# Four chained attention blocks on eight cores: picks from 32 rows, another order at the start, one-head layers tile by tile

### What is the reference?

```python
def L0(x, ctx):   # causal self keys and context keys in one softmax, 16 heads
    q, k, v = split(_ln(x, g1, be1) @ w_qkv + b_qkv); kc, vc = split(ctx @ w_ckv + b_ckv)
    x = x + softmax(q @ cat(k, kc).T * scale + mask) @ cat(v, vc)
    return x + gelu(_ln(_ln(x, g2, be2), gf, bf) @ w1 + b1) @ w2 + b2
def L1(x, ctx):   # self attention, cross attention, gated feed-forward; 16 heads
    x = attention(ln32(x), ln32(x)) + x; x = attention(ln32(x), ctx) + x
    return geglu_ff(ln32(x)) + x
def L2(x, y):     # one head
    x = layernorm(attention_block(x, x) + x, g_d, b_d)     # attention_block ends in a layernorm too
    x = layernorm(attention_block(x, y) + x, g_d, b_d)
    h = gelu(gelu(x @ f0_w + f0_b) @ f1_w + f1_b)
    return layernorm(h + x, g_d, b_d)
def L3(left, right):   # one head
    return softmax(left @ Wq @ (right @ Wk).T * d ** -0.5) @ (right @ Wv) + left
```

### What does the change do?

- Picks: instead of 0/1 matrices of 128 rows, one for each pair of heads (3 x 8 x 128 columns on each side), one of 32 rows repeated in the four row strips (3 x 2 x 128 columns). Each group's products take 32 rows of `parts` at the strip's `tile_position`. The matrices are cleared and filled on VectorE (before: cleared on GpSimd, filled on ScalarE) and lie in `late`.
- Start: jobs get other dependencies and load times, so the queues are in another order; the query bias is scaled on ScalarE; the later weights and broadcasts wait for the first ones to land; 6 and 10 filler products are added.
- One-head layers: each job for both tiles becomes one job for each tile, with its own bank from the rotating three; the fillers there are fewer (before 11, 11, 8 and single ones); the ScalarE tables are fetched after `pt` of block 2's second attention and after `h2`; the store is split in two.

The diff, cut to its core (`qd`, `own`, `pt`, `pv`, `h1`, `h2`, `turn`, `bias` and the second halves of the norms are split by tile in the same way as `Sd`):

```diff
-    return job[0] in ("PV", "nm", "vc") or job[0] == "ST" and job[2] == "B"
+    return job[0] in ("PV", "nm", "vc", "sel") or job[0] == "ST" and job[2] == "B"
...
-    add(("v_ones",), None, [("DVE", 1.8)], [])
-    add(("selz",), None, [("POOL", 2.8)], [])
-    add(("sels",), None, [act(256, 7)], [("selz",)])
-    for key, time, after in ((("k", CAUSAL, 1), 0.9, None), (("k", SELF, 0), 0.9, ("nm", 0)), (("kc", 1), 0.6, ("nm", 0))):
+    add(("v_ones",), None, [("DVE", 1.8)], [("hat", 0, 0)])
+    add(("sels",), None, [("DVE", 2.0)], [])
...
+        if hf:
+            jobs[("stats", 0, hf)][2].append(("hat", 0, 0))
+            jobs[n][2].append(("sel", "k", CAUSAL, 0, 0))
...
+        add(("v", CAUSAL, hf), "R", [mm(P, 2), dve(HT)], [("turn", 0, hf), ("load", "bc0"), ("v_ones",),
+                                                          None if hf else ("sel", "k", CAUSAL, 0, 0)])
...
-        picks_f = [b[:, 0:3 * PAIRS * P // 2] for b in (hid0.rearrange("p f m t -> p (f m t)"),
-                                                       late.rearrange("p a t -> p (a t)"))]
-        picks = [b.bitcast(BF16).rearrange("p (k pr m) -> p k pr m", k=3, pr=PAIRS) for b in picks_f]
+
+
+        picks = late[:, 0, 0:2 * 3 * 2 * P // 2].bitcast(BF16).rearrange("p (s k i m) -> p s k i m", s=2, k=3, i=2)
+        ident32 = sb("ident32", [P, KB], BF16)
...
+        KEPT_BUSY_EARLY = {("sel", "q", CAUSAL, 0, 0): 10}
+
+        def pe_keep_busy_early(pe, n):
+
+            for _ in range(n):
+                pe.matmul(bank("B")[:, 0:512].rearrange("p (a t) -> p a t", t=P), identb[:, :],
+                          identb[:, :].unsqueeze(1).to_broadcast([P, 4, P]), start=True, stop=True)
...
+            r = slice(KB * g, KB * g + KB)
             for i in range(2):
                 for term in range(3):
-                    mm = pe.matmul(ps[:, i * n:(i + 1) * n], picks[0 if key[0] == "q" else 1][:, term, 2 * g + i, :],
-                                   parts[:, o, term, 0:n], start=(term == 0), stop=(term == 2))
+                    mm = pe.matmul(ps[:, i * n:(i + 1) * n], picks[r, 0 if key[0] == "q" else 1, term, i, :],
+                                   parts[r, o, term, 0:n], start=(term == 0), stop=(term == 2),
+                                   tile_position=(KB * g, 0))
...
         def pe_one_head_scores(pe, job):
-            a = job[1]
-            await_taken(pe, ("qd", a))
+            _, a, t = job
+            await_taken(pe, ("qd", a, t))
             for key in ([("kd", hf) for hf in range(HALVES)] if a == "m" else [("kx", a)]):
                 await_taken(pe, key)
             ps = claim(pe, job)
-            for t in range(OT):
-                mm = pe.matmul(ps[:, t * T:t * T + KEYS[a]], qd[:, t * P:(t + 1) * P], one_head_keys(a)[:, :],
-                               start=True, stop=True)
-                mm.then_inc(fills(job) if t == OT - 1 else tile_scored, 1)
+            pe.matmul(ps[:, 0:KEYS[a]], qd[:, own(t)], one_head_keys(a)[:, :], start=True, stop=True)\
+              .then_inc(fills(job), 1)
...
-        KEPT_BUSY = {("turn", 8, 0): 11, ("turn", 9, 0): 11, ("turn", 10, 0): 8, ("pv", "m"): 1, ("pt", "c"): 2,
-                     ("pv", "c"): 1, ("Sd", "c"): 1, ("pt", "d"): 2, ("pv", "d"): 1, ("Sd", "d"): 1, ("qd", "c"): 1,
-                     ("qd", "d"): 1, ("h1",): 1, ("h2",): 1}
+        KEPT_BUSY = {("turn", 8, 0): 6, ("turn", 9, 0): 6, ("turn", 10, 0): 4}
...
             pe.wait_ge(consts, 5)
+            pe_keep_busy_early(pe, 6)
             for job in ORDER["PE"]:
...
-        TABLE_AFTER = {2: ACT.Gelu, 9: ACT.Gelu, 10: ACT.Exp}
+        TABLE_AFTER = {("pt", "c"): ACT.Gelu, ("h2",): ACT.Exp}
...
+        def act_fetch_for_next(act, job):
+
+            if job[0:-1] in TABLE_AFTER and all(ORDER["ACT"].index(job) >= ORDER["ACT"].index((*job[0:-1], t))
+                                                for t in range(OT)):
+                act_fetch(act, TABLE_AFTER[job[0:-1]])
...
+                b = at_col["L0_xattn_b_qkv"]
+                act.mul(colx[:, 0:1], ps[:, b:b + 1], HEAD_SCALE[CAUSAL]).then_inc(q_bias_ready, 1)
...
-            elif what == "sels":
-                act.wait_ge(consts, 5)
-                act.wait_ge(picks_cleared, 2)
-                src = identb.rearrange("p (h r) -> p h r", r=DH)
-                for side, slots in enumerate((Q_SLOTS, K_SLOTS)):
-                    rows_of = picks[side].rearrange("p k pr (par m) -> p k (pr par) m", par=2)
-                    for term in range(3):
-                        for k in slots[term]:
-                            i = act.copy(rows_of[:, term, :, NEG + k:NEG + k + KR - TERMS + 1:TERMS], src)
-                i.then_inc(picks_set, 1)
...
             elif what == "Sd":
-                a, n = job[1], nth[("ACT", job)]
-                ps = bank(turn[job][0])
-                for t in range(OT):
-                    act.wait_ge(dmaxed, OT * (n - 1) + t + 1)
-                    act.activation(probs[:, t, 0:KEYS[a]], ps[:, t * T:t * T + KEYS[a]], ACT.Exp,
-                                   bias=nmx[:, t:t + 1], accum_out=rsum[:, t:t + 1])\
-                       .then_inc(frees(job) if t == OT - 1 else tile_weighed, 1)
+                _, a, t = job
+                act.wait_ge(dmaxed, nth[("DVE", job)])
+                ps = await_bank(act, job)
+                act.activation(probs[:, t, 0:KEYS[a]], ps[:, 0:KEYS[a]], ACT.Exp,
+                               bias=nmx[:, t:t + 1], accum_out=rsum[:, t:t + 1]).then_inc(frees(job), 1)
...
+            tiles = 1 if k >= 6 else TPH
+            st_k, mv_k, ve_k = (norm_tiles(b, k, hf) for b in (st, mv, ve))
+            for t in range(tiles):
...
+            elif what == "sels":
+                dve.memset(picks[:], 0.0).then_inc(picks_begun, 1)
+                dve.wait_ge(consts, 5)
+                with nc.allow_low_precision("one of the four terms is 1, the others are 0"):
+                    dve.tensor_reduce(ident32[:, :], identb.rearrange("p (b m) -> p m b", m=KB), AX.X, ALU.max)\
+                       .then_inc(picks_begun, 1)
+                dve.wait_ge(picks_begun, 2)
+                src = ident32.rearrange("p (i par r) -> p i par r", i=2, r=DH)
+                for side, slots in enumerate((Q_SLOTS, K_SLOTS)):
+                    rows_of = picks[:, side].rearrange("p k i (par m) -> p k i par m", par=2)
+                    for term in range(3):
+                        for k in slots[term]:
+                            i = dve.tensor_copy(rows_of[:, term, :, :, NEG + k:NEG + k + KR - TERMS + 1:TERMS], src)
+                i.then_inc(picks_set, 1)
...
                 _, k, hf = job
                 pool.wait_ge(var_eps, nth[("DVE", job)])
-                pool.tensor_tensor(rs[:, hf, :], ve[:, hf, :], nhalf[:, :], ALU.pow).then_inc(rstd_ready, 1)
+                o, src = (b[:, 0, hf:hf + 1] if k >= 6 else b[:, hf, :] for b in (rs, ve))
+                pool.tensor_tensor(o, src, nhalf[:, 0:1 if k >= 6 else TPH], ALU.pow).then_inc(rstd_ready, 1)
...
-            elif what == "selz":
-                for b in picks_f:
-                    pool.memset(b, 0.0).then_inc(picks_cleared, 1)
...
             if what == "later":
+
+                for there in (w_loaded[0], w_loaded[1], mask_loaded, bc_loaded[0]):
+                    sp.wait_ge(there, 16)
                 load_weights(sp, 2)
...
-                await_taken(sp, ("pv", "d"))
-                sp.dma_start(out.rearrange("(t p) d -> p t d", p=P), to[:, :, :]).then_inc(stored, 16)
+                t = job[1]
+                await_taken(sp, ("pv", "d", t))
+                sp.dma_start(out[t * P:(t + 1) * P, :], to[:, t, :]).then_inc(stored, 16)
```

More of the change, by code:

```diff
@@ L221, in split @@
         return ("stk", *key)
-    for name, there in (("rows", 2.5), ("x0", 2.2), ("x1", 3.1), ("w0", 4.0), ("ctx", 4.8), ("w1", 5.2), ("mask", 5.5),
-                        ("bc0", 6.0)):
+    for name, there in (("rows", 3.0), ("x0", 3.1), ("x1", 5.8), ("w0", 6.0), ("ctx", 7.0), ("w1", 7.5), ("mask", 8.0),
+                        ("bc0", 8.5)):
         add(("load", name), None, [("LOAD_" + name, there)], [])
@@ L228, in plan @@
     add(("mask",), None, [dve(P)], [("load", "mask")])
-    add(("v_ones",), None, [("DVE", 1.8)], [])
-    add(("selz",), None, [("POOL", 2.8)], [])
-    add(("sels",), None, [act(256, 7)], [("selz",)])
-    for key, time, after in ((("k", CAUSAL, 1), 0.9, None), (("k", SELF, 0), 0.9, ("nm", 0)), (("kc", 1), 0.6, ("nm", 0))):
+    add(("v_ones",), None, [("DVE", 1.8)], [("hat", 0, 0)])
+    add(("sels",), None, [("DVE", 2.0)], [])
+    for key, time, after in ((("k", CAUSAL, 1), 0.9, ("sel", "kc", 0, 0)), (("k", SELF, 0), 0.9, ("nm", 0)), (("kc", 1), 0.6, ("nm", 0))):
         add(("ones", *key), None, [("POOL", time)], [after])
     for i in range(1, 3 * HALVES):
-        add(("qzero", i), None, [("POOL", 1.8)], [("nm", i - 1) if i > 1 else None])
```

(147 more changed lines are left out.)

121 lines of the change are left out of this document (53 added, 68 removed).

### What does the profiler show before the change?

The page is one execution under the profiler, slowest core; times in us unless marked ns, Lnnn a source line. Parts: engine busy times, 40 slices in busy tenths (PEclk is TensorE's granted clock), DMA queues, the critical chain, the costliest instruction groups (busy, mean ns, idle before and its releaser), DMA issues.

```text
span 302.6 us, 6143 instructions; the slowest of 8 cores (299.7 to 302.6 us)
## 1 busy us (share of the span) xinstructions
PE 244.5 (81%) x2178; PEld 138.1 (46%) x2178; DVE 174.3 (58%) x492; ACT 168.7 (56%) x289; POOL 51.9 (17%) x123
## 2 busy tenths in 40 slices
PE   0787999999977946687999999988688876859575
PEld 0465766455433614353544445453243565625133
DVE  5459586987942371878588773176262455362431
ACT  5632966466689524243777778868448543402222
POOL 8302333220120101101001010023020210020100
PEclk9999999999999995978999999999979999986879
DMA  5930043020000060012000000301200000000000
GB/s 144 315 126 2 27 125 62 17 50 2 1 2 0 2 182 27 2 52 52 2 3 0 2 2 4 102 2 52 55 0 2 1 2 0 0 0 2 0 0 17
DMA packets 14242, 10.91 MB, mean 36 GB/s; under 512 B 2381, under 2 KB 13831, under 8 KB 14087
## 3 DMA queue, kind: packets, MB, share of 16 engines
q1 hardware_dynamic: 13591, 9.99, 11.7%
q10 hardware_dynamic: 624, 0.54, 0.6%
HBM read 7.41 MB, written 3.12 MB: 35 GB/s over the span
## 4 chain that ended last, share of the span: by engine, by line
PE 58%; DVE 15%; ACT 11%; issue 9%; DMA 4%; POOL 2%; ACTq 1%; POOLq 0%; DVEq 0%
PE psum L865 10%; PE psum L835 9%; PE psum L797 6%; DVE mx L1361 6%; PE psum L765 4%; DMA bc<-in_bc 4%; PE psum L877 3%; PE psum L895 2%; ACT E L1174 2%; PE psum L1009 2%; ACT q_stack L1162 2%; PE psum L861 2%; PE psum L718 2%; PE psum L814 2%; DVE st L1308 2%
## 5 line engine op out<-in xcount | busy, mean ns | idle before, releaser
L1361 DVE TENSOR_REDUCE mx<-psum 128x2 f32<-128x308 f32 (+5 forms) x176 | 94.1, 583 | 25.3 <-PE psum L793 10.5
L1174 ACT ACTIVATE E<-psum 128x1024 f32<-128x1024 f32 (+1 forms) x72 | 70.3, 977 | 32.7 <-PE psum L835 21.4
L1162 ACT COPY q_stack<-psum 2x512 bf16<-2x512 bf16 x48 | 27.5, 572 | 17.4 <-PE psum L814 16.6
L835 PE MATMUL psum<-q_stack,k_stack 114*128 114x256 bf16 (+1 forms) x224 | 35.6, 269 | 0.7 <-ACT hid L1192 0.7
L865 PE MATMUL psum<-E,v_self 128*9 128x256 f32 (+1 forms) x448 | 33.1, 366 | 0.9 <-ACT acc_s L1182 0.6
L797 PE MATMUL psum<-k_stack,q_stack 114*128 114x512 bf16 (+3 forms) x96 | 28.2, 328 | 1.7 <-DVE k_stack L1459 0.6
L1612 POOL TENSOR_SCALAR nm<-mx 128x8 bf16<-128x8 f32 x24 | 5.8, 242 | 129.7 <-DVE mx L1361 80.5
L835 PEld LDWEIGHTS psum<-q_stack,k_stack 114*128 114x128 bf16 x224 | 20.8, 99 | 8.9 <-issue 3.7
L1473 DVE RECIPROCAL rden<-psum 128x8 f32<-128x8 f32 x24 | 4.9, 205 | 27.2 <-PE psum L1009 27.1
L1600 POOL TENSOR_TENSOR rs<-ve,nhalf 128x2 f32<-128x2 f32 x17 | 12.1, 712 | 45.4 <-DVE ve L1315 45.4
L797 PEld LDWEIGHTS psum<-k_stack,q_stack 114*128 114x128 bf16 x96 | 8.7, 96 | 18.6 <-issue 15.2
(11 more groups left out here) (183 smaller groups left out, 419.9 us busy)
## 6 DMA issues: line engine op xcount, KB each, us to landing
q_stack<-q_scratch SPq DMA_DIRECT2D x10, 192.0 KB, 3.3
wset<-in_weights SPq DMA_DIRECT2D x1, 1664.0 KB, 16.8
bc<-in_bc SPq DMA_DIRECT2D x1, 960.0 KB, 12.9
q_scratch<-parts SPq DMA_DIRECT2D x5, 192.0 KB, 2.1
wset<-in_weights SPq DMA_DIRECT2D x1, 832.0 KB, 10.6
k_stack<-k_scratch SPq DMA_DIRECT2D x4, 192.0 KB, 3.9
q_scratch<-parts SPq DMA_DIRECT2D x5, 128.0 KB, 1.9
k_scratch<-parts SPq DMA_DIRECT2D x2, 192.0 KB, 2.4
```

What stands on the lines that cost most here:

```text
L835: mm = pe.matmul(ps[:, j * HT:j * HT + HT - q0], k, q, start=True, stop=not masked)
L1162: i = act.copy(q_stack[r:r + NEG, HALVES * a + hf, 4 * g + r // TILE_ROWS:4 * g + 4:2, :], ps.bitcast(BF16)[r:r + NEG, 0:2 * HT].rearrange ...
L1174: r = act.activation(e[:, :, 0:m], ps.rearrange("p (j t) -> p j t", j=4)[:, :, 0:m], ACT.Exp)
L1361: dve.tensor_reduce(o, src, AX.X, ALU.max).then_inc(frees(job), 1)
```

### What were the times without the change?

| | before |
|---|---|
| time, median of 2 runs | 305.97 us (303.98 to 307.96) |
| the profiled execution: its time | 304.45 us |
| its span (core 7, the slowest) | 302.6 us |
| spans of the 8 cores | 299.7 to 302.6 us |
| busy: TensorE, VectorE, ScalarE, GpSimd | 244.5, 174.3, 168.7, 51.9 us |

### What was expected?

The prediction took waits on chains to bound the kernel's two ends and TensorE its middle. From 305.97 us it took 4.5 for the start and 5.5 for the tail, giving 296.0 us, range 290.5 to 301.5.

### Faster or slower?

Run time went up by 1.5%.

| | before | after |
|---|---|---|
| time, median | 307.09 us (10 runs) | 310.53 us (11 runs) |
| ratio after to before | | 1.015, 95% interval 1.0111 to 1.019 |
| the profiled execution: its time, its span | 304.45, 302.6 us | 311.51, 309.7 us |
| spans of the 8 cores | 299.7 to 302.6 us | 302.9 to 309.7 us |
| mean granted clock of the cores | 0.919 to 0.947 | 0.855 to 0.88 |

What follows compares the result with a forecast made beforehand.

Steps and rivals of the forecast that it cites:

- The middle: Between the kernel's two ends: bound by TensorE and left alone by the change, so given no term.
- The start: Kernel's beginning, up to the first scores: these come 3 to 6 us earlier, 4.5 in the likeliest case.
- The tail: From first one-head scores (258.51 us) to the store (300.38), a 41.9 us chain: 5.5 us gained.
- 8 us spared: One-head layers: half of each pair of instructions leaves a tile's chain, estimated to spare 8 us.
- 3 given back: One-head layers: 3 us given back; VectorE does both tiles' norms, so the second tile trails by 2 to 3 us.
- 0.8 from the table load: One-head layers: 0.8 us gained by fetching earlier a table load of 1.28 us.
- GpSimd's power: One-head layers: its 0.72 us stays whole in each of five norms, now run twice.
- the ways to the other side: Whole kernel: reordered tiles, lower clock and switches eat both gains, 307 us; no own chance (within 2% 0.20, slower 0.04).
- reordered tiles: New job order queues tile 1's work ahead of tile 0's; part of the joint 307 us case, not sized alone.
- a switch for each product of 32 rows: Products of 32 rows cost a switch each; part of the joint 307 us case, not sized alone.
- The picks: At the start, picks for query and keys: as many columns stream, so their 4.59 us shrinks little.

### Why was the prediction wrong: the queues of the middle were rebuilt, at a cost of 9.5 us?

The forecast was 296.0 us, 290.5 to 301.5, faster; measured were 310.53 us, 1.5% slower (ratio 1.015, 1.0111 to 1.019). The main cause of the outcome is that the scheduler, given the start's new costs and dependencies, laid out the queues of the engines anew in the middle of the kernel. With the changed kernel whole, but the jobs from the first self-attention round on in the order of before (round 8 of 24; a round is one attention for one half of the rows and four heads), the time was 301.04 us: 9.5 us less, from the order of the jobs and the PSUM banks that the scheduler assigns with it. Filler products, below, are TensorE products that nothing reads.

- **The middle.** The prediction said that the change "leaves the TensorE-bound middle alone" and gave it no term. This step failed. The diff shows edits of the scheduler's start entries, and the scheduler is greedy over one list, so any entry can move every later job. With the start's half of the diff alone the kernel took 316.05 us against 306.51. Part of the loss has an address: the gated feed-forward of half 0 was queued between the products of the last two cross-attention rounds, and the last of them ended at 243.40 us instead of 236.57 on core 0. Making it wait for that round brought 3.9 us back (306.65 us; 4.8 us by the ratios to before). Most of the rest has an address in the traces too, though no run changed it alone: between the ends of rounds 19 and 20 the new queues put the projection and norm statistics of half 0 ahead of the next score maxima on VectorE, and this stretch takes 15.8 to 16.7 us over the cores against 12.4 to 12.9 with the old queues. About 1.5 us more goes in the one-head layers, 43.2 to 44.4 us against 41.3 to 42.9, at a granted clock of 0.62 to 0.63 against 0.65 to 0.74.
- **The start: 4.5 us earlier.** The mechanism was seen, the gain was not. The first scores started 2.5 us earlier on core 0 (17.22 against 19.67), and 2.1 to 4.5 us earlier on the seven cores where before they started by 20.1 us. The first round ended at 47.4 us on core 0 against 46.6, and at 45.2 to 48.8 over the cores against 46.8 to 49.5. In the first 20 us TensorE was busy for 14.97 us instead of 9.93 on core 0, and 5.49 us of that were fillers; from 20 to 60 us it was full in both (38.45 us and 38.32 before, of 40), at a granted clock of 0.90 instead of 1.00. From 15 to 30 us that clock was 0.76, 0.50 and 0.71 in three stretches of 5 us. This fits a lead that is lost to the clock while TensorE is full, but no run held the clock there, so it is not shown. Comparing the changed kernel under the old queues (301.04 us) with the one-head half alone (301.90 us) leaves 0.9 us for the start, less than the intervals tell apart.
- **The tail: 5.5 us from splitting by tile and from tables.** The sum of its terms was off by a little: 8 us spared, 3 given back and 0.8 from the table load make 5.8, not 5.5. The mechanism was right, and the cut of the fillers was put at nothing. The stretch of the one-head layers took 43.0 us before and 43.2 after on core 0, at a mean granted clock of 0.88 and then 0.63; with the old fillers put back it took 38.9 us at 0.91, and the kernel 306.80 instead of 310.53 us. So the split and the earlier fetches, which no run takes apart here, are worth about 4 us in that stretch on core 0 with the old fillers (44.1 to 39.0 us in the median of the cores, there at a granted clock of 0.91 against 0.83), and the cut of the fillers cost 3.7 us of the whole. GpSimd's power, which was to stay whole at 0.72 us, takes 0.55 to 0.60 us for one tile. The clock stood among the ways to the other side, but priced together with reordered tiles and a switch for each product of 32 rows; no run prices either.
- **What the sum left out.** The condition on the Gelu fetch is one line among the table edits. In the kernel before, the fetch stood between two rounds' exponentials and brought a second load with it. With this line alone the kernel of before took 303.56 us against 306.57: 3.0 us. The Trainium skill (ScalarE: Activation LUTs, What ACT_TABLE_LOAD costs) gives 1283 ns for the load and about 2.66 us for a switch with its drain. The 1.28 us agree; the 2.66 us do not, as here two switches cost 2.96 us together, and the measurement decides.
- **The picks.** They were said to shrink little from 4.59 us, and 72 products kept TensorE busy for 8.04 us before and 7.95 us after on core 0, there in part at the lower clock. The 4.59 us themselves were read on core 7, where the first 18 of these 24 products ran at about half speed (1.41 to 1.49 us for six, then 0.82); on core 0 the same 24 took 3.1 us. By the Trainium skill (TensorE: Matmul & The Clock Gate, Why this matters for your kernels) a product of 32 rows takes as long as one of 128, and a gain comes from several at once; the trace agrees on the first: six products of 256 columns in one strip took 0.81 us with 32 rows and 0.82 with 128.

Laid end to end, from 306.5 us (before measured 307.09, 306.51 and 306.57 us beside the three sets of runs): the table line -3.0, the rest of the one-head half -1.6 (together 301.90), the start -0.9 (301.04), the new queues +9.5 give 310.5 us, the 310.53 measured. Each step is the difference of two neighbouring kernels, so the sum closes by construction and checks nothing; the -1.6 and the -0.9 are smaller than the intervals of the runs.

The lower clock is not the main cause. The changed kernel with the old queues had a mean granted clock of 0.877 to 0.904 over its cores, hardly above the 0.855 to 0.88 of the changed kernel and well below the 0.919 to 0.947 of before, and it was faster than before all the same. It still has its part in the two places named above: 3.7 us through the cut fillers, and what the new queues lose in the one-head layers.

### What carries over to other kernels?

Where a scheduler orders the work from estimated costs, a local edit of its entries is a change to the whole kernel: replay it, compare the queues far from the edit, and test the edit once with the old queues held fixed. Follow one event for each stage (here the end of each round) through both traces; the stage in which a lead turns into a lag names the place, even where no line of the diff stands. Put each one-line condition in a diff of many hunks to its own row of the profile, and before fillers are cut, read the granted clock of the stretch that they serve.

### What did the runs show of the hardware?

In the page of the changed kernel (core 1) the granted clock stands near full from the first slice. Yet the first six fillers, at 1.95 us, took 2.74 us (0.46 us each), and ten equal ones at 8.28 us took 2.32 us (0.23 us each). The array ran at half the speed there, though the slice shows 9 tenths. The page of before shows 9 tenths in its first slices as well, and on its core, 7, six equal products took 1.49 us and a little later 0.82:

```profile
19.17 1.49 PE L765 MATMUL psum<-parts,late 128*128 128x256 bf16 x6
...
21.70 0.82 PE L765 MATMUL psum<-parts,late 128*128 128x256 bf16 x6
```

So in the first 20 us of both kernels the durations of equal products say more of the clock than its row does.

Row strips can work at the same time. On core 1 of the changed kernel, twelve products of 32 rows and 256 columns in two strips start interleaved between 12.67 and 13.45 us, 0.07 us apart in the mean; six in one strip, from 14.41 us, start 0.11 us apart, as those of 128 rows did before. Only starts are compared, as the ends of products are modelled. Most groups stood alone in the queue, and the busy time of all 72 products hardly moved (8.04 and 7.95 us).
